# Transformer block on 8 cores: the value tiles' transfers issued from ScalarE's queue instead of SyncE's

## The diff under test

The transfers of the value tiles (9 to 13) of the second to fourth quarter are issued by ScalarE. Tiles evicted since the last round's exponentials are kept in a list and sent right behind the exponentials of the next round, after a wait for VectorE's half of the tile. The wait for the reads of the slot's old values moves with them. SyncE keeps the transfers of queries and keys, and those of the first quarter as they were.

```diff
+        def by_scalar(a, f):
+
+            return a > 0 and f >= V_TILE
+
...
                     if a >= 2 and b == 0:
                         sp.wait_ge(s_mm, (a - 1) * GQ)
-                    if a >= 2 and b == V_TILE:
-                        sp.wait_ge(v_mm, (a - 1) * GQ)
                     if a == 0 and b == V_TILE:
 
                         sp.wait_ge(wq_low, PAIRS)
                     sp.wait_ge(u_low, a * FT + b + 1)
-                    send(sp, qkv_stored, a, b, lambda f, r: a > 0 or not by_pool(f, r))
+                    send(sp, qkv_stored, a, b, lambda f, r: not (by_scalar(a, f) or a == 0 and by_pool(f, r)))
...
             high_weights(0)
+            made = []
             for step, a, b in order:
...
                     last.then_inc(u_high, 1)
+                    if by_scalar(a, b):
+                        made.append((a, b))
+                if step == "E":
+
+                    for c, f in made:
+                        if c >= 2 and f == V_TILE:
+                            act.wait_ge(v_mm, (c - 1) * GQ)
+                        act.wait_ge(u_low, c * FT + f + 1)
+                        send(act, qkv_stored, c, f, lambda f, r: True)
+                    made = []
```

## What the kernel has to compute

```python
DH = D // H            # D = 576, H = 16 heads, DH = 36
ada = jax.nn.silu(c) @ ada_w + ada_b
shift_msa, scale_msa, gate_msa, shift_mlp, scale_mlp, gate_mlp = jnp.split(ada, 6, axis=1)
x = x + gate_msa[:, None, :] * _attention(_modulate(_layernorm(x), shift_msa, scale_msa), qkv_w, qkv_b, proj_w, proj_b)
x = x + gate_mlp[:, None, :] * _mlp(_modulate(_layernorm(x), shift_mlp, scale_mlp), fc1_w, fc1_b, fc2_w, fc2_b)

def _attention(x, qkv_w, qkv_b, proj_w, proj_b):
    n, t, d = x.shape
    qkv = (x @ qkv_w + qkv_b).reshape(n, t, 3, H, DH)
    q, k, v = (qkv[:, :, 0], qkv[:, :, 1], qkv[:, :, 2])
    attn = jax.nn.softmax(jnp.einsum('nthd,ntkd->nthk', q * DH ** (-0.5), k), axis=-1)
    out = jnp.einsum('nthk,ntkd->nthd', attn, v)
    return out.transpose(0, 2, 1, 3).reshape(n, t, d) @ proj_w + proj_b
```

## The kernel as it stood

| | before |
|---|---|
| median of 3 runs | 471.61 us (470.22 to 472.31) |
| profiled execution: its own time / span of its slowest core (7) | 474.73 us / 473.2 us |
| busy over the span: TensorE / VectorE / ScalarE / GpSimd | 88% / 56% / 40% / 23% |
| 92 to 105 us: TensorE / ScalarE busy of 13.00 us | 10.01 / 10.04 us |
| 136 to 150 us: TensorE / ScalarE busy of 14.00 us | 11.78 / 9.10 us |
| 184 to 200 us: TensorE / ScalarE busy of 16.00 us | 14.24 / 9.80 us |
| 250 to 300 us: TensorE / ScalarE busy of 50.00 us | 48.20 / 16.52 us |

### Profiler output for the unedited kernel

One profiled execution on the slowest core, in us unless ns is written; L12 is line 12 of the kernel. 1 busy time (PEld: TensorE's weight loads), 2 busy tenths in 40 slices (PEclk: granted clock), 3 DMA queues, 4 the chain that ended last, 5 costly groups with the idle time before them and its releaser, 6 DMA issues.

```text
span 473.2 us, 11355 instructions; the slowest of 8 cores (461.4 to 473.2 us)
## 1 busy us (share of the span) xinstructions
PE 418.4 (88%) x3848; PEld 355.9 (75%) x3848; DVE 267.1 (56%) x592; ACT 187.6 (40%) x458; POOL 106.8 (23%) x109
## 2 busy tenths in 40 slices
PE   0389999579798887989899999999999999999995
PEld 0368778469597676878787788888888888888884
DVE  0778857387547958799738565644235432342224
ACT  2146457578447465777542333122111221121110
POOL 4614443044026989402131000000000000000000
PEclk9999999869898889999999999999999999999998
DMA  7997779832845597621001222000001000010001
GB/s 189 318 273 140 105 135 262 228 98 64 176 100 141 133 296 199 155 75 53 1 1 52 60 93 75 21 31 1 2 1 51 1 1 2 1 51 1 0 2 51
DMA packets 30962, 43.10 MB, mean 91 GB/s; under 512 B 3783, under 2 KB 20437, under 8 KB 30778
## 3 DMA queue, kind: packets, MB, share of 16 engines
q1 hardware_dynamic: 24987, 23.61, 20.5%
q0 software_dynamic: 2880, 9.74, 8.0%
q10 hardware_dynamic: 3039, 9.02, 6.6%
HBM read 30.28 MB, written 2.36 MB: 69 GB/s over the span
## 4 chain that ended last, share of the span: by engine, by line
PE 71%; DVE 8%; DMA 7%; issue 6%; ACT 4%; POOL 1%; SPq 1%; DVEq 0%; ACTq 0%; POOLq 0%
PE ps L1151 22%; PE ps L1312 21%; PE ps L1185 13%; PE ps L1277 5%; DMA big<-qkv_out 4%; PE ps L1095 2%; DMA stage_gates<-biases 2%; PE ps L1238 2%; DMA tok<-L_cond_fc_w 2%; DVE qkv_out L924 1%; PE ps L1222 1%; ACT probs_h L779 1%; DVE w_l L860 1%; DVE stats L815 1%; PE ps L1229 1%
## 5 line engine op out<-in xcount | busy, mean ns | idle before, releaser
L1312 PE MATMUL ps<-big 128*128 128x288 f16 x864 | 116.3, 286 | 0.5 <-DVE big L1033 0.5
L804 ACT ACTIVATE big<-ps,f_bias 128x256 f32<-128x256 f32 x72 | 34.1, 474 | 171.9 <-PE ps L1151 168.8
L1312 PEld LDWEIGHTS ps<-big 128*128 128x128 f16 x864 | 84.4, 98 | 20.2 <-issue 0.7
L1185 PE MATMUL ps<-xh,big 128*128 128x256 f16 (+1 forms) x504 | 78.1, 291 | 15.7 <-DVE qkv_out L924 14.4
L1031 DVE CAST big<-big 128x256 f16<-128x256 f32 x72 | 21.0, 292 | 99.8 <-ACT big L804 99.8
L1185 PEld LDWEIGHTS ps<-xh,big 128*128 128x128 f16 (+1 forms) x504 | 51.1, 105 | 26.6 <-issue 18.3
L1151 PE MATMUL ps<-xh,w_h 128*128 128x256 f16 x360 | 62.8, 273 | 0.2 <-issue 0.2
L1151 PE MATMUL ps<-xh,w_l 128*128 128x256 f16 x360 | 58.9, 273 | 0.0
L1151 PE MATMUL ps<-xl,w_h 128*128 128x256 f16 x288 | 43.2, 273 | 0.0
L1151 PEld LDWEIGHTS ps<-xh,w_h 128*128 128x128 f16 x360 | 35.2, 98 | 6.1 <-issue 0.3
L924 DVE SCALAR_TENSOR_TENSOR qkv_out<-ps,qkv_out 128x256 f16<-128x256 f32 (+1 forms) x60 | 24.8, 417 | 24.7 <-ACT qkv_out L751 24.5
(11 more groups left out here) (137 smaller groups left out, 668.8 us busy)
## 6 DMA issues: line engine op xcount, KB each, us to landing
big<-qkv_out SPq DMA_DIRECT2D x116, 64.0 KB
stage_gates<-L_cond_fc_w SPq DMA_DIRECT2D x9, 576.0 KB, 3.9
big<-L_cond_qkv_w ACTq DMA_DIRECT2D x7, 640.0 KB, 17.3
tok<-L_cond_fc_w POOLq DMA_DIRECT2D x6, 576.0 KB, 6.1
w_l<-L_cond_ada_w ACTq DMA_DIRECT2D x4, 576.0 KB, 12.7
w_l<-L_cond_ada_w POOLq DMA_DIRECT2D x4, 576.0 KB, 10.5
out<-tok SPq DMA_DIRECT2D x3, 576.0 KB, 2.8
tok<-x_blocks ACTq DMA_DIRECT2D x1, 1152.0 KB, 28.5
```

Source lines behind the costliest of these rows:

```text
L804: act.activation(gelu[:, m % 3, :], ps[:, fc1_bank(m), 0:QT], ACT.Gelu, bias=f_bias[:, m:m + 1], scale=1 / WSCALE).then_inc(gelu_done, 1)
L1185: last = pe.matmul(ps[0:m, bank, 0:QT], wa[:, 0:m], xa[:, quarter(a)], start=(i == 0), stop=(i == PASSES - 1))
L1312: last = pe.matmul(ps[:, 2 * u + k, 0:HALF], ga[:, m % 3, u * P:(u + 1) * P], wa[:, m, k * HALF:(k + 1) * HALF], start=(m == 0 and i == 0) ...
```

## On the chip

The edit cost 2.7% of the run time.

| | before | after |
|---|---|---|
| median | 470.92 us (467.08 to 472.31) | 482.99 us (481.67 to 484.68) |
| ratio, 95% interval | | 1.0267 [1.0221, 1.0314] |
| profiled execution: its own time / span of its slowest core | 474.73 / 473.2 us | 481.67 / 480.1 us (core 4) |

The kernel became 12.1 us slower. The profiled execution of the kernel before was one of its longer ones, so the two traces differ by less than the medians. A median is over all executions of a kernel, while a ratio leaves out those in which the cores of a die showed a lower granted clock, so the two need not agree to the last tenth of a per cent.

A forecast was written before the change was run, and what follows sets the result against it. In the attention rounds no engine was taken as full; a chain from TensorE through VectorE and ScalarE and back sets the time. 471.6 + 8 (delays) - 2 (caught up) = 477.6 us; predicted 477.5, range 471 to 485.

The forecast's parts named there:

- Slower, and by more than half a per cent.: Whole kernel: predicted 477.5 us, range 471 to 485, with chance 0.73 of being slower by over 0.5%.
- The issues lie behind the exponentials.: Attention rounds on ScalarE: two issues behind the exponentials of a round with a 3.02 us wait for TensorE cost nothing.
- the first batch of each quarter: First group of ScalarE's transfer issues in each quarter of the attention: counted as free.
- ScalarE starts no activation while it issues.: Attention rounds: 30 issues hold ScalarE for 19 to 31 us, in nine rounds of two or four.
- Six batches at 0.5 to 2 us, 8 together, and 2 caught up.: Attention: the other six batches cost 0.5 to 2 us each, about 8 us together; TensorE catches up some 2 us.
- An issue costs 0.63 us, up to 1.05 in a long run.: On SyncE's queue: one issue took 3.78 / 6 = 0.63 us, and 23.02 / 22 = 1.05 us in a long run.
- Little comes back from SyncE's queue.: Chain's two long DMA waits, 16.58 and 7.14 us: not behind value stores, so relieving SyncE's queue returns little.
- The strongest way to the other side: Second queue frees slots and weights earlier, a third of 24 us goes: about 466 us; faster by over 0.5%: 0.13.

## Looking back

### Why the loss was twice the forecast

The main cause of the measured outcome: ScalarE stands still while it issues a transfer, and the changed kernel lets it do so in front of the exponentials, on which the transposes and everything behind them wait. The thirty issues took 0.616 us each in the middle and kept nine rounds' exponentials waiting for 20.4 us. With ScalarE merely held about as long in the same places by thirty copies to a tile that nobody reads, and no transfer moved, the kernel took 480.78 us against 470.92 before and 482.99 with the change. That is 9.9 of the 12.1 us; the last 2 lie within the noise, and no run says what they are.

- *Slower, and by more than half a per cent.* The forecast was 477.5 us within 471 to 485; measured were 482.99 us. The direction and the range held, the size did not: a loss of 5.9 us was forecast, 12.1 came.
- *The issues lie behind the exponentials.* This step failed, and it was a misreading of the code. The new block stands in the step of the exponentials, but above them. The forecast therefore let two issues of a round run out in idle time behind the exponentials (a wait of 3.02 us in one round) and counted the first batch of each quarter free. Those three batches held the exponentials for 1.95, 2.32 and 2.95 us, and the last, of four issues, is the longest pause of all. With the issues really moved behind the exponentials the kernel took 478.38 us, near the 477.5 that was forecast for the wrong place. The closeness is luck rather than proof of the sum: TensorE waited 2.1 us for late values in that run, which the sum didn't have. That the measured 482.99 us still lie within the stated range is owed to its width, not to the mechanism.
- *ScalarE starts no activation while it issues.* Right for the activations that stand behind the issue in the program, and they are what counts here. An activation ahead of it can still start: the `shift` of one round began at 185.03 us, within an issue of 0.60 us that began at 184.97.
- *Six batches at 0.5 to 2 us, 8 together, and 2 caught up.* Mis-sized, by the same error. Nine batches cost time and not six. Of their 20.4 us of pauses 12.4 us came through as waits of TensorE's transposes, up to 3.1 us each, where the kernel before had 2.4 us of such waits. The forecast had also left out the price behind a pause: TensorE starts again at the lower clock (below). About 2.2 us were caught up later, as forecast.
- *An issue costs 0.63 us, up to 1.05 in a long run.* Right at the lower end: 0.55 to 1.77 us, 0.616 in the middle on ScalarE's queue, 18 to 20 us for thirty on the eight cores, where 19 to 31 were forecast.
- *Little comes back from SyncE's queue.* Right in size. With ten fewer issues in each of three quarters the long DMA wait of the first rounds went from 16.58 to 14.85 us, and the late load was issued at 156.46 in place of 158.77. The queue was behind in the second quarter: its first value transfer left at 86.8 us, and on ScalarE's queue at 78.7. ScalarE's evictions did wait for transfers to land, 4.7 us in the middle of the eight cores, and 3.0 with the change; but with the copies, and no transfer moved, it was 2.8 us, so this isn't shown to be a gain from the queue. With everything on SyncE again and the values held back until the round's shift, the time was that of the kernel before (471.75 against 470.38 us, ratio 1.0005 [0.9975, 1.0035]). The strongest way to the other side, that a second queue frees slots and weights earlier, gave no gain of time that any run shows.

The Trainium skill, page "DMA: Bandwidth & Descriptors", section "Issuing engines are not separate DMA queues", says that transfers issued on several engines share the same DMA engines, and that this "will only save the time on the sequencer it takes to initiate the DMA, which is usually small relative to the DMA itself". The sizes agree here: 0.616 us an issue, against 3.6 us in the middle from issue to landing, which is on record for the sixteen of these transfers that GpSimd issues. In this kernel the time is saved on an engine with idle time and charged to one in the chain of every round.

The pauses and the clock. The chain of waits of the changed kernel around round 20, with the last issue, the exponentials, TensorE's four transposes and the 14 products of a tile:

```profile
187.40 0.62 ACTq L450
...
188.70 0.64 ACT probs L784 x2
189.34 0.24 issue
189.58 1.09 PE ps L1251 x4
190.66 2.59 PE ps L1198 x14
```

The same two pieces in the chain of the kernel before in round 21, without a pause ahead of them:

```profile
190.02 0.47 PE ps L1238 x4
190.49 1.53 PE ps L1185 x14
```

The table of stretches of the changed kernel (time of the stretch, busy times and counts of TensorE's products and loads, VectorE, ScalarE, GpSimd, then the granted clock of TensorE, the DMA share and GB/s) says what lies between:

```profile
178.00:187.00 9.00, 6.81 (x78) 6.14 (x76) 7.41 (x11) 2.58 (x8) 8.72 (x4) 1.00 0.94 246
187.00:189.50 2.50, 0.16 (x3) 0.04 (x1) 0.00 (x0) 1.31 (x6) 2.36 (x2) 0.95 0.55 101
189.60:191.60 2.00, 2.00 (x10) 1.63 (x11) 1.62 (x5) 1.17 (x4) 1.85 (x2) 0.50 0.33 65
193.00:200.00 7.00, 5.45 (x66) 4.62 (x63) 2.44 (x7) 3.23 (x11) 0.00 (x0) 1.00 0.15 37
```

TensorE did nearly nothing for 2.5 us (0.16 us busy), and behind that the granted clock was 0.50, the level of 1.2 GHz, where it had been 1.00 (2.4 GHz) before. The four transposes took 1.09 in place of 0.47 us and the tile 2.59 in place of 1.53: 1.7 us more on top of the pause, in one round. Over 75 to 235 us the mean granted clock of the traced core went from 0.93 to 0.89 (from 0.94 to 0.91 in the middle of the eight cores). No run separates the clock's part of the 12.1 us from that of the pauses; the run that held ScalarE with copies contains both.

The loss per quarter isn't even. With the fourth quarter's transfers back on SyncE 4.0 us of the 12.1 were left, so three of the nine pauses made two thirds, though they are hardly longer (7.7 us together, against 5.7 and 7.0 in the quarters before). From round 20 on, where they begin, the kernel walks its steps in another order (`LATE_ROUND`). In rounds 20 and 21 ScalarE first waits for a tile that TensorE has just made (3.29 and 1.98 us), and the exponentials wait for its eviction, then for VectorE's half of it, and then for the issues; in the earlier rounds the tile evicted there is one of the round before, and ScalarE doesn't wait for it. That this order is what makes the three pauses dear was only read from the timeline and the code, and not tried.

### What to carry to other kernels

A transfer that is moved to a computing engine's queue costs that engine its issue time, here 0.6 us each, at the very place in its program where it stands; read from the code which instruction it stands in front of, and who waits for that one. Before relieving a queue that looks full, see in the waits how long anyone waits at its end, here 4.7 us in all. And price a new pause of TensorE of 2 to 3 us with the slower products behind it, not by its length alone.

### What was not expected of the hardware

- ScalarE starts to issue before the activations ahead of it have ended. With the issues behind the exponentials the first one began while three of the four exponentials were still to run, and four issues (0.59 and 2.19 us) left 1.98 us of idle time. The timeline of ScalarE in that kernel:

```profile
185.84 0.37 ACT L776 ACTIVATE probs<-ps,shift 128x128 f32<-128x128 f32 x1
186.05 0.59 ACTq L450 DMA_DIRECT2D big<-qkv_out  x1
186.11 0.88 ACT L776 ACTIVATE probs<-ps,shift 128x128 f32<-128x128 f32 x3
186.67 2.19 ACTq L450 DMA_DIRECT2D big<-qkv_out  x3
188.97 0.39 ACT L715 ACTIVATE xh<-ps 128x256 f16<-128x256 f32 x1 [1.98 <-issue]
```

- Halving the issues did more than halve the loss: 3.2 us with one of the two transfers of each value tile on ScalarE, 12.1 us with both. TensorE's waits for exponentials grew by 3.2 and by 9.2 us (middle of the eight cores).
